# Moving one score tile and two exps by one slot in a cross-attention pipeline

### What does this kernel compute?

```python
def _L0_xattn_ref(query, kv, Wq, bq, Wkv, bkv, Wo, bo):   # HID 512, NHEAD 32, NKV 8, HDIM 128, G 4
    scale = 1.0 / np.sqrt(HDIM)
    q = (query @ Wq + bq).reshape(B, L, NKV, G, HDIM)
    k_, v_ = jnp.split(kv @ Wkv + bkv, 2, axis=-1)
    ...
    scores = jnp.einsum('blkgd,bmkd->bkglm', q, k) * scale
    attn = jax.nn.softmax(scores, axis=-1)
    o = jnp.einsum('bkglm,bmkd->blkgd', attn, v).reshape(B, L, NHEAD * HDIM)
    return o @ Wo + bo
```

### Which lines change?

The second half of row tile 0 goes from slot 1 to slot 0, for TensorE and VectorE. ScalarE's exps of row tile 0 go from behind the `ph` copy of slot 2 to behind that of slot 1, those of row tile 1 from slot 5 to slot 4. Nothing else is different.

```diff
-S_SLOT = {0: ((0, 0),), 1: ((0, 1),), 3: ((1, 0), (1, 1))}
-EXP_SLOT = {2: 0, 5: 1}
+S_SLOT = {0: ((0, 0), (0, 1)), 3: ((1, 0), (1, 1))}
+EXP_SLOT = {1: 0, 4: 1}
 O_SLOT = {1: 0, 2: 1, 3: 2, 4: 3, 5: 4}
```

### Where does the old version spend its time?

How to read it: one execution, slowest core, us unless ns; L and a number is a source line. 1 busy time by engine, 2 the same in 40 slices (tenths; PEclk the granted TensorE clock), 3 DMA queues, 4 the chain that set the end, 5 groups by cost and what they waited for, 6 DMA issues and landing times.

```text
span 3219.9 us, 50519 instructions
## 1 busy us (share of the span) xinstructions
PE 3067.4 (95%) x19632; PEld 2739.4 (85%) x19632; DVE 1707.3 (53%) x3516; ACT 1466.0 (46%) x3368; POOL 335.5 (10%) x359
## 2 busy tenths in 40 slices
PE   6899999999889999999988999999998999999998
PEld 5798989897679898989767989898966898989895
DVE  4464646455546464646454636464645463646464
ACT  3453535444445353535453535353535453535353
POOL 2110101010111010101010101010101010101010
PEclk8899999999899999999989999999998999999999
DMA  3101010101210101010121010101012101010102
GB/s 118 41 27 40 27 40 27 38 29 60 87 48 19 40 27 40 27 40 27 66 80 66 1 60 7 42 25 40 27 66 81 66 1 66 1 66 1 54 13 79
DMA packets 38393, 137.89 MB, mean 43 GB/s; under 512 B 4240, under 2 KB 4368, under 8 KB 31376
## 3 DMA queue, kind: packets, MB, share of 16 engines
q1 hardware_dynamic: 38160, 134.67, 12.2%
HBM read 132.56 MB, written 2.10 MB: 42 GB/s over the span
## 4 chain that ended last, share of the span: by engine, by line
PE 78%; DVE 9%; issue 7%; ACT 5%; DMA 0%; POOL 0%; SPq 0%; DVEq 0%; ACTq 0%; POOLq 0%
PE bank L705 29%; PE sp L705 23%; PE dn L705 15%; PE bank L830 9%; DVE mneg L579 4%; ACT ph L475 2%; DVE ot L599 1%; ACT pn L410 1%; PE sp L760 1%; ACT pbuf L437 1%; DVE mb L585 1%; DVE pl L627 1%; DVE t L535 0%; ACT pt L417 0%; DVE stats L509 0%
## 5 line engine op out<-in xcount | busy, mean ns | idle before, releaser
L627 DVE TENSOR_TENSOR pl<-bank,ph 128x512 fp32r<-128x512 f32 (+1 forms) x896 | 581.0, 649 | 516.1 <-ACT ph L475 500.7
L475 ACT ACTIVATE ph<-bank 128x512 fp32r<-128x512 f32 (+1 forms) x896 | 495.0, 567 | 698.9 <-PE bank L830 698.0
L705 PE MATMUL dn<-ph,vh 128*128 128x256 f32 (+1 forms) x1664 | 542.7, 326 | 0.0
L830 PE MATMUL bank<-cst,pbuf 128*128 128x128 f32 (+1 forms) x3328 | 512.0, 273 | 0.8
L579 DVE TENSOR_REDUCE mneg<-sp 128x1 f32<-128x800 f32 (+1 forms) x512 | 492.5, 985 | 24.0 <-PE sp L705 22.6
L437 ACT ACTIVATE pbuf<-sp,mb 128x800 f32<-128x800 f32 (+1 forms) x512 | 470.4, 927 | 53.6 <-DVE mb L585 53.5
L705 PE MATMUL dn<-ph,vl 128*128 128x256 f32 (+1 forms) x1664 | 464.9, 279 | 0.0
L705 PE MATMUL dn<-pl,vh 128*128 128x256 f32 (+1 forms) x1664 | 464.4, 279 | 0.0
L830 PEld LDWEIGHTS bank<-cst,pbuf 128*128 128x128 f32 (+1 forms) x3328 | 397.2, 140 | 75.3 <-issue 53.6
L705 PE MATMUL sp<-kh,qh 128*128 128x400 f32 (+1 forms) x1024 | 378.5, 370 | 12.9 <-ACT pbuf L437 3.7
L361 POOL TENSOR_SCALAR ot<-ot,cst 128x256 f32<-128x256 f32 x128 | 118.6, 926 | 2380.2 <-DVE ot L599 2380.2
(11 more groups left out here) (122 smaller groups left out, 4585.7 us busy)
## 6 DMA issues: line engine op xcount, KB each, us to landing
stage<-in_wq SPq DMA_DIRECT2D x32, 1024.0 KB, 4.9
wob<-in_wo SPq DMA_DIRECT2D x128, 256.0 KB, 3.9
stage<-in_wkv SPq DMA_DIRECT2D x17, 1024.0 KB, 4.8
wqkv<-in_ws SPq DMA_DIRECT2D x17, 769.0 KB, 4.3
stage<-in_ctx_t SPq DMA_DIRECT2D x16, 800.5 KB, 5.5
wos<-in_ws SPq DMA_DIRECT2D x17, 256.5 KB, 4.0
wbt<-in_wb SPq DMA_DIRECT2D x4, 1024.0 KB, 5.9
xt<-in_x_t SPq DMA_DIRECT2D x5, 512.0 KB, 3.2
```

The source lines that it names most:

```text
L475: nc.scalar.activation(ph[0:rows, (t * NS + k) % 3, 0:cols], bank[slot_at(n, s) % RING][0:rows, 0:cols], ACT.Copy).then_inc(hi_ok, 1)
L627: nc.vector.tensor_tensor(pl[0:rows, (t * NS + k) % 3, 0:cols], bank[slot_at(n, s) % RING][0:rows, 0:cols], ph[0:rows, (t * NS + k) % 3, 0 ...
L705: return nc.tensor.matmul(dst, lhs, rhs, start=first, stop=final)
L830: last = nc.tensor.transpose(bank[at_ring % RING][0:w, col:col + P], pbuf[:, n % 2, tb, i * P:i * P + w], ident)
```

### How long did it take before?

| what | value |
|---|---|
| median of 3 runs | 3222.02 us (3221.31 to 3222.94) |
| the profiled execution | 3221.85 us, its span 3219.9 us |
| TensorE matmul (PE) busy | 3067.4 us, 95% |
| TensorE weight load (PEld) busy | 2739.4 us, 85% |
| VectorE (DVE) busy | 1707.3 us, 53% |
| ScalarE (ACT) busy | 1466.0 us, 46% |
| granted TensorE clock, mean | 0.975 |
| chain that ended last, by engine | PE 78%, DVE 9%, issue 7%, ACT 5% |

### Faster or slower?

New time over old: 1.0331, so slower.

The changed kernel took 3328.53 us (median of 6 runs, 3326.42 to 3329.63), against 3221.66 us for the kernel before in the same session: a ratio of 1.0331, 95% interval 1.0318 to 1.0344. It is 106.9 us slower, or 0.95 us for each of the 112 heads that prepare a next one. The granted clock is 0.974, against 0.975 before.

The account below looks back on a forecast made before the run. The prediction took TensorE to bound the kernel in the cross-attention heads. A new wait of 131 us less the old wait of 35.5 us left some 95 us of loss: 3318 us, range 3275 to 3350 us.

Parts of the forecast that it names:

- two exps ahead of the copy delay slot 5's low part to 3.16 us after the bias: Slot 5: two exps 1.82 us, copy 0.60, low part 0.69, gaps about 0.05; freed 3.16 us after row tile 1's bias.
- a new wait of 1.17 us a head, 131 us: Next head's slot 0: TensorE waits about 1.17 us to weigh slot 5, 131 us over all heads.
- the bias of row tile 1 can't come much sooner: Slot 4: row tile 1's exps can't start much sooner; their bias ends 1.83 us after TensorE begins the slot.
- branch of 0.4 us: Row tile 1: VectorE reaches the maxima sooner, the bias comes 0.4 us earlier, and the loss is near 55 us.
- branch near 120 us: Slot 4: TensorE arrives sooner and VectorE doesn't follow, so the loss is nearer 120 us.
- TensorE had one regular wait, in slot 3: Slot 3: row tile 1's scores wait for row tile 0's exp, 0.32 us a head, 35.5 us in all.
- the early bias of row tile 0 removes the wait of slot 3: Slot 3: row tile 0's bias and exps come about a slot earlier, the wait goes, gain up to 35.5 us.
- The sum, 131 less 35.5, some 95 us: Whole kernel: the new wait on slot 5, 131 us, less the old slot 3 wait, 35.5 us, loses some 95 us.
- The way to the other side: Row tile 1's exps clear before slot 5's copy is needed; about 3185 us; chance 0.06 for faster by over 0.2%.

### Why the prediction came out right

The main cause: ScalarE works its queue in order, and the change puts two exps ahead of the high-part copy of slot 5, which TensorE needs, with the low part that VectorE makes from it, in slot 0 of the next head. TensorE's weight loads then wait 137.5 us in all for slot 5's low part, where they waited for none before. With only this part of the change the kernel took 3360.1 us against 3222.9 us; with only the other part, the early scores and exps of row tile 0, 3208.3 us; and with the second of the two exps put back behind the copy, 3222.9 us instead of 3328.5.

- The step that two exps ahead of the copy delay slot 5's low part to 3.16 us after the bias (the value made from the row maxima, without which the exps can't start): right. In the changed kernel the bias ended at 1561.35 us and the low part at 1564.54, 3.19 us later. One exp takes 0.93 us. The Trainium skill's page "ScalarE: Activation LUTs", section "What ACT_TABLE_LOAD costs", gives 280 ns and 0.833 ns for each element for an ACTIVATE whose bias is read through a pointer; for 800 elements that makes an estimate of 946 ns, and the trace has 931 ns on average.
- The step that this is a new wait of 1.17 us a head, 131 us: right in size. With these exps moved alone the kernel lost 137.3 us; in the whole change the wait was 137.5 us, 1.23 us a head.
- The step that the bias of row tile 1 can't come much sooner: right that it still came too late, but it did move. It ended 1.56 us after TensorE began slot 4, where it was 1.83 us before, so 0.27 us earlier; the two maxima of row tile 1 still take VectorE 1.88 us behind the low part of slot 3. By itself 0.27 us would be worth 30 us over 112 heads. (The prediction's own branch of 0.4 us is worth 45 us and would leave a loss of 51, not 55; for its branch near 120 us it has no working.)
- The step that TensorE had one regular wait, in slot 3: this one missed. A small wait before transposes, 15.2 us in all, went too (53.6 to 38.4 us), and TensorE was ready to weigh slot 5 3.57 us after it began slot 4, where it was 3.82 us before. That is 0.25 us sooner and undid the 0.27 us of the bias, so that the new wait came out at the predicted size partly by luck.
- The step that the early bias of row tile 0 removes the wait of slot 3 and gives back up to 35.5 us: the mechanism was right, the term too large. The wait fell from 35.5 us to almost nothing, but with row tile 0 moved alone the kernel gained 14.5 us. The prediction overlooked that the scores of slot 1 had covered ScalarE's copy of the last head's sum: without them TensorE waited 17.9 us for that copy in the kernel with row tile 0 moved alone, and 18.1 us in the whole change.
- The sum, 131 less 35.5, some 95 us: measured 106.9 us. The waits of the weight loads come near it: 143.7 new for low parts (137.5 for slot 5's and 6.2 once a pass for slot 4's), 18.1 new for the copy, less 35.5, less the 15.2 before transposes, which makes 111.1 us. The three terms that the prediction did not have, 6.2 and 18.1 more and 15.2 less, leave 9.1 us, so here too misses partly cancel. The two parts don't add up on their own: 137.3 less 14.5 would be 122.8 us. With only the exps of row tile 1 moved the wait was 1.40 us a head, 157.0 us, and in the whole change 19.5 us less for slot 5, which can account for the difference; the bias came 1.81 us after the start of slot 4 there and 1.56 in the whole change. Why the wait is shorter there was not tested by a run of its own.
- The way to the other side, that the exps of row tile 1 would be out of the way in time and only the old waits vanish, some 3185 us: it would have needed the bias more than a microsecond earlier, and it came 0.27 us earlier.

That the copy of the last head's sum is what halves the gain of row tile 0 is read from the trace and not shown by a run: with that copy taken earlier in slot 1 the wait went, but a wait of the transposes of slot 3 for slot 1's low part took its place, and the kernel took 3222.7 us instead of 3208.3.

### What carries over to other kernels?

When long work is moved up in the queue of an engine that works in order, look at the short instruction that it overtakes, and at who needs that one and when: here ScalarE was busy 44% of the time, and a copy of 0.60 us, held back 1.7 us in each head, cost 3%. Find how early the long work can start at all; if its input comes hardly sooner, as here (0.27 us), moving it up mainly delays what was in front. And work that is taken out of a slot may have been covering a wait there: ask what the engine will do next, and whether that is ready.

### What was not expected of the hardware?

The profile's releaser is inferred and can name the wrong engine for a wait of about 0.2 us. In the kernel with row tile 0 moved alone, waits of 22.1 us in all before the transposes of slot 0 were put down to a low part. The last that had ended was slot 5's, which the program doesn't make them wait for: it orders them behind slot 4's low part and an exp of row tile 1. Slot 5's low part ended at 1519.06 us, and the instruction that reads out that exp's row sums at 1519.25, 0.11 us before the transposes' weight load at 1519.36; in the kernel before, the same pair of read-out and load stood 0.11 us apart as well (1513.97 to 1514.08). In the changed kernel, which takes this exp earlier, the wait is gone, though slot 5's low part comes later.
